# A graph network's node table: VectorE copies the plain rows, and rectified nodes are made three chunks ahead

## What was changed

VectorE copies `zN` from PSUM, in its loop ahead of the first subtraction; ScalarE's copy goes. The store waits for VectorE's first subtraction (`s_rr`), which stands behind the copy in VectorE's order, and no longer for ScalarE's copies (`s_st`). In the second and third layers ScalarE rectifies three chunks, and then one more ahead of each chunk's bf16 copy, where it rectified all 13 first.

```diff
@@ VectorE, the loop over chunks
                         if c >= 2:
                             v.wait_ge(s_lo, l * CH + c - 1)
                         t0, t1 = o // P, (o + w) // P
+                        nc.vector.tensor_copy(zN[:, t0:t1, :], turned(c, w).rearrange("p (t d) -> p t d", d=D))
                         nc.vector.tensor_tensor(emsg[:, c % 2, 0:w].rearrange("p (t d) -> p t d", d=D),
                                                 turned(c, w).rearrange("p (t d) -> p t d", d=D),
                                                 zp[:, t0:t1, 0, :], ALU.subtract).then_inc(s_rr, 1)
@@ ScalarE
                     def store(c):
-                        a.wait_ge(s_st, l * CH + c + 1)
+                        a.wait_ge(s_rr, l * CH + c + 1)
                         for t, k, n, rows_ in node_rows(table, c):
                             a.dma_start(rows_, zN[0:n, t:t + k, :]).then_inc(s_tab, 16)
@@
                     if l == 0:
                         pairs(0, 0, 0)
                         pairs(0, 0, 1)
-                    else:
-                        for c, (o, w) in enumerate(chunks):
-                            nc.scalar.activation(acc[:, o:o + real[c]], acc[:, o:o + real[c]], ACT.Relu,
-                                                 bias=shf[:, 0:1], scale=scl[:, 0:1]).then_inc(s_rl, 1)
+
+                    def rectify(c):
+                        o = chunks[c][0]
+                        nc.scalar.activation(acc[:, o:o + real[c]], acc[:, o:o + real[c]], ACT.Relu,
+                                             bias=shf[:, 0:1], scale=scl[:, 0:1]).then_inc(s_rl, 1)
+
+                    if l > 0:
+                        for c in range(3):
+                            rectify(c)
                     for c, (o, w) in enumerate(chunks):
                         t0, t1 = o // P, (o + w) // P
+                        if l > 0 and c + 3 < CH:
+                            rectify(c + 3)
                         a.wait_ge(s_tp, l * CH + c + 1)
                         nc.scalar.copy(zp[:, t0:t1, 0, :],
-                                       turned(c, w).rearrange("p (t d) -> p t d", d=D))
-                        nc.scalar.copy(zN[:, t0:t1, :],
                                        turned(c, w).rearrange("p (t d) -> p t d", d=D)).then_inc(s_st, 1)
                         if c >= 1:
                             mid_part(c - 1)
                             store(c - 1)
```

## The program it belongs to

```python
def _L0_gnn_ref(x, edge_index, edge_attr, batch, W1, b1, g_mlp, be_mlp, W2, b2, g_out, be_out):
    src, dst = (edge_index[0], edge_index[1])
    for i in range(L):                                   # L = 3
        msg = jax.nn.relu(x[src] + edge_attr)
        aggr = jax.ops.segment_sum(msg, dst, num_segments=N_NODES)
        h = x + aggr
        h = h @ W1[i] + b1[i]
        h = jax.nn.relu(_bn(h, g_mlp[i], be_mlp[i]))
        h = h @ W2[i] + b2[i]
        h = _bn(h, g_out[i], be_out[i])
        if i != L - 1:
            h = jax.nn.relu(h)
        x = h
    return x

h = jnp.maximum(_layernorm(x, axis=-1), 0.0)
x = x + _L0_gnn_ref(h, edge_index, edge_attr_128, ...)
h = jnp.maximum(_layernorm(x, axis=-1), 0.0)
x = x + _L1_gnn_ref(h, edge_attr_64, src, dst, ...)
```

## The kernel as it stood

| what | us |
|---|---|
| median of 3 runs (6625.24 to 6636.58) | 6626.12 |
| the profiled execution | 6641.5 |
| its span | 6639.8 |
| VectorE busy, whole span | 4094.0 |
| ScalarE busy, whole span | 1946.9 |
| GpSimd busy, whole span | 4251.4 |
| ScalarE busy in 3293 to 3322, the third layer's first stage | 27.49 |
| VectorE busy in the same stretch | 16.73 |
| TensorE busy in the same stretch | 12.49 |

### Profiler output for the unedited kernel

How to read it: one execution, slowest core, us unless ns; L and a number is a source line. 1 busy time by engine, 2 the same in 40 slices (tenths; PEclk the granted TensorE clock), 3 DMA queues, 4 the chain that set the end, 5 groups by cost and what they waited for, 6 DMA issues and landing times. The chain is left out here.

```text
span 6639.8 us, 124367 instructions
## 1 busy us (share of the span) xinstructions
PE 5103.6 (77%) x42653; PEld 4632.6 (70%) x42654; DVE 4094.0 (62%) x8719; ACT 1946.9 (29%) x3229; POOL 4251.4 (64%) x4309
## 2 busy tenths in 40 slices
PE   2565665665666689999799999769888889988886
PEld 1555555555555589999699989657777778777775
DVE  6655655655655477777777777744555544554556
ACT  1444444444444543333433333300000000000002
POOL 3677777777777355555255555267777777777771
PEclk7777777777777799999999999966677666677775
DMA  8667666667666377777477777433333333333331
GB/s 189 212 241 246 227 242 244 224 231 245 231 238 228 118 265 260 262 265 268 173 261 267 267 264 260 142 98 82 80 81 87 80 84 79 83 84 83 82 78 45
DMA packets 672658, 1194.13 MB, mean 180 GB/s; under 512 B 215824, under 2 KB 469772, under 8 KB 659168
## 3 DMA queue, kind: packets, MB, share of 16 engines
q1 hardware_dynamic: 444510, 835.83, 36.0%
q0 software_dynamic: 137216, 285.72, 15.2%
q10 hardware_dynamic: 90754, 70.59, 3.4%
HBM read 920.33 MB, written 271.41 MB: 179 GB/s over the span
## 5 line engine op out<-in xcount | busy, mean ns | idle before, releaser
L763 POOL DMA_INDIRECT work<-table,idx x1584 | 1526.0, 963 | 1132.1 <-DVE idx L884 473.7
L1565 POOL DMA_INDIRECT work<-table,idx x1616 | 1611.3, 997 | 632.3 <-issue 508.7
L1098 PE MATMUL wps<-work 128*128 128x136 f32 x10404 | 1632.2, 303 | 183.9 <-ACT work L956 171.2
L1098 PEld LDWEIGHTS wps<-work 128*128 128x128 f32 x10404 | 1403.1, 203 | 254.3 <-ACT work L956 212.6
L852 DVE TENSOR_TENSOR work<-nps,ring 128x544 f32<-128x544 f32 (+1 forms) x1326 | 941.6, 710 | 1029.5 <-PE wps L1098 975.2
L753 POOL DMA_INDIRECT slots_d<-xden x1088 | 1096.1, 1007 | 458.8 <-issue 323.2
L956 ACT ACTIVATE work<-work 128x512 f32<-128x512 f32 (+1 forms) x1326 | 822.5, 620 | 1615.9 <-DVE work L856 1549.0
L856 DVE TENSOR_TENSOR work<-nps,ring 128x512 f32<-128x512 f32 (+1 forms) x1326 | 895.6, 675 | 57.0 <-PE nps L1087 55.5
L1587 PE MATMUL nps<-we,work 128*128 128x256 f32 x1616 | 711.3, 536 | 136.5 <-ACT work L1794 136.5
L1087 PE MATMUL nps<-zall,xden 128*128 128x128 bf16 (+1 forms) x10404 | 727.8, 220 | 11.5 <-DVE zall L897 11.5
L1623 PE MATMUL wps<-work 128*128 128x64 f32 x3232 | 585.6, 351 | 127.6 <-DVE work L1759 98.9
(11 more groups left out here) (261 smaller groups left out, 5318.1 us busy)
## 6 DMA issues: line engine op xcount, KB each, us to landing
ring<-slots_d SPq DMA_DIRECT2D x102, 3315.0 KB, 13.5
work<-in_edge_attr SPq DMA_DIRECT2D x195, 512.0 KB
xden<-in_edge_attr SPq DMA_DIRECT2D x136, 512.0 KB, 4.8
slots_d<-xden SPq DMA_DIRECT2D x68, 994.5 KB
onehot_d<-work ACTq DMA_DIRECT2D x408, 128.0 KB
work<-in_edge_attr SPq DMA_DIRECT2D x201, 256.0 KB
work<-table,idx POOLq DMA_INDIRECT x3200
slots_d<-xden SPq DMA_DIRECT2D x68, 663.0 KB
```

The lines of the kernel that those rows point to most:

```text
L763: nc.gpsimd.indirect_dma_start(gx[:, s, j * D:(j + 1) * D], None, table, bass.IndirectOffsetOnAxis(ap=idx[:, s, j:j + 1], axis=0),).then_i ...
L1098: last = nc.tensor.matmul(wps[par][:, 0:SW], emsg[:, i, t * D:(t + 1) * D], edst[:, i, t, :], start=(q == 0 and t == 0), stop=(q == QUADS ...
L1565: nc.gpsimd.indirect_dma_start(gx[:, s, j * DH:(j + 1) * DH], None, table2, bass.IndirectOffsetOnAxis(ap=idx[:, s, j:j + 1], axis=0)).then ...
```

## Timing with the edit

About level: a run takes 0.22% more time than it did.

The changed kernel takes 6643.22 us (median of 12 runs, 6631.51 to 6657.26), the kernel before 6625.68 us beside it (median of 12, 6618.62 to 6644.20). The ratio is 1.0022, with a 95% interval of 1.0014 to 1.0031: slower by 9 to 21 us. The forecast was 6623 us, with 6614 to 6634 as its range.

What follows compares the result with a forecast made beforehand. VectorE was to become the bound of the table stage in layers 2 and 3, GpSimd carrying the first layer. Saving 4 us there and losing up to 1 us in the first gave -3 us: 6623 us, between 6614 and 6634.

Steps and rivals of the forecast that it cites:

- What bounds the stage: Table stage, second and third layers: ScalarE sets the end before the change, VectorE becomes the bound after, 1.82 us a chunk.
- VectorE's time for a chunk: VectorE's loop in the table stage: a copy and two subtractions, one starting each 0.60 us, 1.82 us a chunk.
- ScalarE is never late: Table stage, layers 2 and 3: ScalarE needs 1.69 us a chunk for three operations, less than VectorE's 1.82 us.
- the strongest way to slower: Table stores meet more loads, their issue holds ScalarE, VectorE waits: 5 us in each of three layers, 6640 us; chance 0.04.
- The sum for the second and third layers: Third layer's table stage: 2.7 + 0.6 + 12 x 1.82 + 1.5 = 26.6 us, saving 2.0; both layers save 4 us.
- The first layer: First layer's table stage: loop slows from 1.48 to 1.82 us a chunk, delaying the copy GpSimd's scatter needs; up to 1 us lost.
- Nothing changes elsewhere: Whole kernel: the change acts only in the stage ahead of each layer's aggregation, so nothing was added for other parts.

## Review

### Why the prediction was wrong

The prediction was 6623 us, 3 us faster and in effect no change; the measured time is 6643 us, a ratio of 1.0022 (1.0014 to 1.0031). The main cause is the copy that VectorE took over: with the copy on VectorE and nothing else changed the kernel took 1.0039 of the time before, and with only the rectification made ahead it took 1.0000. How the copy costs is shown for the stages that make the node table; they hold less than half of the loss, and the rest is in part open.

- **What bounds the stage.** That ScalarE set the end of the table stage before and VectorE would after was right. In the trace after, VectorE's copies follow each other without a wait for ScalarE wherever no store is in the way, and TensorE's first gather waits for VectorE's last subtraction.
- **VectorE's time for a chunk.** This term was mis-sized: three operations 0.60 us apart, 1.82 us. It took 1.99 us: 0.61 + 0.60 + 0.79. The spacing was read from two operations that took 1.29 us together; they are the first subtractions of the first two chunks, the one pair of the loop with no such wait between them. The last gap, 0.79 us, is the one where the next chunk's copy stands behind a wait for a semaphore that the subtraction just issued raises when it ends; the second chunk's copy, which has no such wait, started 0.60 us behind the operation ahead of it. Before the change VectorE had slack there, and the wait cost nothing. Over 12 chunks it is 12 x 0.17 = 2.0 us in each layer, all that the second and third layers' table stages were to gain.
- **ScalarE is never late.** This step failed. The sum gave ScalarE 1.69 us a chunk and left out the issue of the table stores, which stands in its program order. With rectification ahead the stores begin sooner, while the stage's loads still keep the DMA engines busy (stretches of the changed kernel's third layer, with busy times of PE, PEld, DVE, ACT and POOL, the granted clock, the DMA share and GB/s):

```profile
3290.00:3300.00 10.00, 7.79 (x32) 5.91 (x31) 7.35 (x12) 9.29 (x16) 0.00 (x0) 0.50 0.89 366
3300.00:3310.00 10.00, 3.38 (x13) 2.15 (x12) 6.45 (x12) 6.21 (x11) 0.00 (x0) 0.50 1.06 367
3310.00:3320.00 10.00, 1.53 (x6) 0.90 (x6) 9.48 (x18) 5.65 (x12) 0.00 (x0) 0.50 0.60 181
```

The issues of the first three stores still took 0.37 to 0.39 us in the first of these stretches. The fourth to sixth took 3.08, 2.81 and 2.37 us, and VectorE waited 3.55 us for the bf16 copies behind them; from 3310 us on an issue took 0.37 us again. With the stores issued from SyncE's queue both stages fell from 31 to 27.9 us. The prediction had named such holds as the strongest way to slower and gave it a chance of 0.04, far too small. That its price of 6640 us lies near the measured 6643 is luck: it took 5 us in each of three layers, and the holds cost 3.1 us in two of them and none in the first, where VectorE never waited for ScalarE's copies.
- **The sum for the second and third layers.** Forecast 26.6 us for the third, 2 us less than before, and as much saved in the second. Measured 30.9 and 31.1 us, 1.3 and 2.5 us more than before: 2.0 us from the wait and 3.1 us from the stores, less 0.7 us by which the rest of the third's sum was too high.
- **The first layer.** Forecast: up to 1 us lost. ScalarE's copy for the scatter ran at 122.94 instead of 119.58 us and GpSimd waited 2.78 us for it. The stage was 81.8 to 82.1 us in the four traces with VectorE's copy there and 79.7 to 81.5 us in the four without: about 1.5 us. Whether they reach the end of that layer isn't seen: it took 2217 to 2238 us in the eight traces, and 2217 us, the least, in the changed kernel. With the first layer put back as before the ratio stayed at 1.0023, so it isn't where most of the loss lies.
- **Nothing changes elsewhere.** The sum took this for granted, and this step failed too. From the second layer's stage to the third's last batch norm the changed kernel took 1982.5 us against 1971.05, 11.5 us more, and the two stages are only 3.8 us of it. The other 7.7 us are not all an accident of one trace: outside the stages this stretch was 3.6 to 7.7 us longer than before in the four traces with VectorE's copy in the first layer, and in the other three between 2.2 us shorter and the same. Part of them goes with TensorE's granted clock. The second layer's batch norm began near the lower of the two clock levels (1.2 of 2.4 GHz) in the changed kernel, at 0.55, and at 1.00 before (stretches as above):

```profile
3256.80:3260.40 3.60, 3.17 (x8) 1.50 (x9) 1.30 (x3) 1.67 (x3) 0.00 (x0) 1.00 0.00 0
```

```profile
3400.00:3420.00 20.00, 18.14 (x193) 17.64 (x192) 15.32 (x28) 6.45 (x11) 9.89 (x11) 0.91 0.72 258
3250.50:3254.00 3.50, 3.08 (x4) 1.51 (x5) 0.36 (x2) 0.69 (x1) 0.00 (x0) 0.55 0.00 0
```

The first fence is the kernel before, the second the changed one. That batch norm took 38.4 us instead of 36.5 (3250.54 to 3288.91, and 3256.85 to 3293.30). The supergroup that met the dip to 0.91 took 29.5 us; the same one took 27.5 us before and 27.8 us in the three other traces with VectorE's copy in the first layer. Just ahead of the batch norm TensorE was idle for 1.76 us in the changed kernel and for 1.75 us before, so what it did there doesn't tell why the clock differed.

Most of the remaining 4 us is lost in the aggregation loops, 0.1 us in every pass over two supergroups (54.42 against 54.30 us), and in each layer at one place of every pass. In the second layer it is VectorE's addition of a finished supergroup to `acc`: it starts 0.97 us behind the operation ahead of it in the kernel before, 1.07 us in the changed one, and 0.97 us in the kernel whose first layer is as before (two rows of each, in this order):

```profile
2691.34 0.69 DVE L856 TENSOR_TENSOR work<-nps,ring 128x512 f32<-128x512 f32 x1
2692.31 0.30 DVE L865 TENSOR_TENSOR acc<-wps,acc 128x136 f32 x1 [0.28 <-PE wps L1098]
```

```profile
2683.55 0.69 DVE L856 TENSOR_TENSOR work<-nps,ring 128x512 f32<-128x512 f32 x1
2684.62 0.30 DVE L865 TENSOR_TENSOR acc<-wps,acc 128x136 f32 x1 [0.38 <-PE wps L1104]
```

```profile
2688.95 0.69 DVE L856 TENSOR_TENSOR work<-nps,ring 128x512 f32<-128x512 f32 x1
2689.92 0.30 DVE L865 TENSOR_TENSOR acc<-wps,acc 128x136 f32 x1 [0.28 <-PE wps L1109]
```

TensorE's product, which it waits for, is not later: it starts 26.58 and 26.59 us behind the previous such addition in the first two traces. Between two of VectorE's own register instructions ahead of it, which wait for nothing, 0.11 us more pass. In the third layer another instruction of the pass is the late one. All four traces with VectorE's copy in the first layer have this and the four without it don't. These loops execute the same instructions in all eight; what differs is how many instructions stand ahead of them in VectorE's program. The copy adds 13 in each layer, so 26 ahead of the second layer's loop and 39 ahead of the third's; with the first layer as before it is 13 and 26, and the loops are as fast as before. This points to the place of the code as the cause, and away from the table stage. It is not shown: no run moved these loops and nothing else. The kernel with the first layer as before, slower by 15 us in its times and by 1.4 us in this stretch of its one trace, is not explained by it.

The account, then: 3.8 us in the stages of layers 2 and 3, some 1.5 us in the first layer's, and 7.7 us outside the stages, together 13 us, against a measured 9 to 21 us. The 3.8 us are shown. The 1.5 us are shown in the stage and not in the whole. Of the 7.7 us, about 3.6 us go with the granted clock (1.9 in the batch norm, 1.7 in the one supergroup), and most of the rest with the 0.1 us in each pass; what causes either is open. That the sum falls within the measured range is weak support, as it rests on one trace of each kernel. Nor is the size of the loss firm: the changed kernel with only its attention part moved in memory took 1.0007 (0.9997 to 1.0016) of the time before.

### What to carry to other kernels

Before work is moved to the engine with slack, lay out that engine's whole cycle with its waits: a wait on its own previous result is free while it idles and is paid in full once it is the bound. Count the DMA issues in an engine's program order as work, and ask what the transfers will meet if they start earlier; a store that took 0.37 us to issue behind the loads took 3 us among them. Instructions added ahead of a loop can go with a change of its time, though it executes nothing else than before: look at such loops too. And where two profiled executions agree to 2 us while the medians differ by 17 us, compare stages, not spans.

### What the runs showed of the hardware

- Issuing the store of a chunk (128 partitions, 512 floats each) took 0.37 to 0.39 us for the first three stores of a stage, although the DMA engines already moved 366 GB/s, then 3.08, 2.81 and 2.37 us for the next three at 367 GB/s, and 0.37 us again at 181 GB/s. The long ones blocked the engine behind them, for up to 2.52 us. The Trainium skill ("DMA: Bandwidth & Descriptors", section "Issuing engines are not separate DMA queues") says that all such DMAs end on the same 16 engines, and that another issuing engine saves only the sequencer's time, usually small. Here the sequencer's time was not small: with the stores moved from ScalarE's queue to SyncE's the stage took 27.9 us instead of 31.1.
- Two VectorE operations of 0.68 us start 0.60 us apart, and 0.79 us apart where the second stands behind a wait for the first's semaphore.
- Thirteen rectifications in a row took 8.93 us, 0.69 us each. The time to the next instruction was 0.72 us where one stood between other ScalarE work, so taking them out of their row cost little.
- Fifteen more instruction fetches in a loop of the attention part cost nothing measurable (0.9984 to 1.0006).
- The second layer's aggregation loop took 54.42 instead of 54.30 us a pass where 26 more instructions stood ahead of it in VectorE's program, and the third layer's where 39 did; with 13 and 26 more they were as fast as before. In the second layer the 0.11 us appeared between two register instructions of VectorE.
